# Second edge layer: bias products over 128 rows with zeros, the output's two first, and a last block of edges of 256 columns

## The diff under test

The tiles `rows`, `ones` and `has_k` get 128 partitions in place of four. The rows from the fifth on are zero, and so add nothing. VectorE clears `rows` once in the first edge layer, and `has_k` once at the start of the second; the loads of `has_k` wait for that. The output's bias is added by two matmuls of 512 columns, which come ahead of the twelve products of the block, in place of four of 256 columns, one ahead of each tile's three. The last block is computed on `wide(k)`, its first 256 columns, by all engines, and its per-tile work on two tiles.

```diff
-        has_k = sb("e1_has_k", [4, 2, B], F32R)
+        has_k = sb("e1_has_k", [P, 2, B], F32R)
...
+        def wide(k):
+            return slice(0, tiles(k) * P)
...
+            sp.wait_ge(has_k_clear, 1)
             load_has_k(0)
             load_has_k(1)
...
-                    pe.matmul(pL[:, oc], K.rows[:, 0, oc * P:(oc + 1) * P], has_k[:, k % 2], start=True, stop=False)
+                    pe.matmul(pL[:, oc, wide(k)], K.rows[:, 0, oc * P:(oc + 1) * P], has_k[:, k % 2, wide(k)], start=True, stop=False)
...
-                for j in range(J):
+                for two in range(tiles(k) // 2):
+                    pe.matmul(pM[:, two * 2 * F:(two + 1) * 2 * F].rearrange("p (j f) -> p j f", j=2), K.ones[:],
+                              K.rows[:, 1].rearrange("p (a f) -> p a f", a=1).to_broadcast([P, 2, F]), start=True, stop=False)
+                for j in range(tiles(k)):
                     cols = slice(j * P, (j + 1) * P)
-                    pe.matmul(pY[:, j], K.ones[:], K.rows[:, 1], start=True, stop=False)
-                    last = mm3(pe, pY[:, j], (m2p[0][:, cols], m2p[1][:, cols]), (w3(K.wl_h), w3(K.wl_l)), False, True)
+                    last = mm3(pe, pY[:, j], (m2p[0][:, cols], m2p[1][:, cols]), (w3(K.wl_h), w3(K.wl_l)), False, j % 2 == 1)
...
-                act.activation(hidp[r][0][:], hid[r][:], ACT.Copy).then_inc(hid_hi, 1)
+                act.activation(hidp[r][0][:, :, wide(k)], hid[r][:, :, wide(k)], ACT.Copy).then_inc(hid_hi, 1)
...
+            dve.memset(has_k[:].bitcast(F32), 0.0).then_inc(has_k_clear, 1)
...
-        self.rows, self.ones = sb("rows", [4, 2, F], F32R), sb("ones", [4, P], F32R)
+        self.rows, self.ones = sb("rows", [P, 2, F], F32R), sb("ones", [P, P], F32R)
```

More of the change, by code:

```diff
@@ L44, in __init__ @@
         assert self.NB % 2 == 0 and self.NP % 2 == 1 and self.EB % 2 == 1 and self.EB >= 5
-        assert self.ET == 2 * self.NP and (self.NB * B - nodes) % J == 0
+        assert self.ET == 2 * self.NP and (self.NB * B - nodes) % J == 0 and self.tail_tiles % 2 == 0
 def mm3(pe, out, lhs, rhs, first, last):
@@ L452, in _ @@
             dve.memset(K.ones[:].bitcast(F32), 1.0)
+            then(dve.memset(K.rows[:].bitcast(F32), 0.0))
             then(dve.tensor_scalar(out=keep_l[:], in0=K.part[0:4], scalar1=2.0, scalar2=None, op0=ALU.is_ge))
@@ L465, in _ @@
             for n in range(2):
-                then(dve.scalar_tensor_tensor(out=K.rows[:, n], in0=rows_h[:, n], scalar=keep_h[:, 0:1],
+                then(dve.scalar_tensor_tensor(out=K.rows[0:4, n], in0=rows_h[:, n], scalar=keep_h[:, 0:1],
                                               in1=rows_l[:, n], op0=ALU.mult, op1=ALU.add))
@@ L1140, in edges1 @@
             sem(n) for n in ("m1_done", "m1_on", "m1_hi", "m1_lo", "m2_done", "m2_on", "m2_hi", "m2_lo"))
+        has_k_clear = sem("has_k_clear")
         y_done, u_done, st_done, mv_done, v_done, rs_done, nb_done, o_done = (
@@ L1198, in deviations @@
             def deviations(k):
+                some = slice(0, tiles(k))
                 pool.wait_ge(mv_done, k + 1)
-                pool.tensor_scalar(out=nm[:], in0=mv[:, :, 0], scalar1=-1.0, scalar2=None, op0=ALU.mult)
-                pool.tensor_scalar(out=v[:], in0=mv[:, :, 1], scalar1=EPS, scalar2=None, op0=ALU.add).then_inc(v_done, 1)
+                pool.tensor_scalar(out=nm[:, some], in0=mv[:, some, 0], scalar1=-1.0, scalar2=None, op0=ALU.mult)
+                pool.tensor_scalar(out=v[:, some], in0=mv[:, some, 1], scalar1=EPS, scalar2=None, op0=ALU.add).then_inc(v_done, 1)
                 pool.wait_ge(v_done, k + 1)
-                pool.tensor_tensor(out=rs[:], in0=v[:], in1=K.minus_half[:, 0:J], op=ALU.pow).then_inc(rs_done, 1)
+                pool.tensor_tensor(out=rs[:, some], in0=v[:, some], in1=K.minus_half[:, some], op=ALU.pow).then_inc(rs_done, 1)
                 pool.wait_ge(rs_done, k + 1)
-                pool.tensor_tensor(out=nb[:], in0=nm[:], in1=rs[:], op=ALU.mult).then_inc(nb_done, 1)
+                pool.tensor_tensor(out=nb[:, some], in0=nm[:, some], in1=rs[:, some], op=ALU.mult).then_inc(nb_done, 1)
             def store(k):
@@ L1248, in relation @@
                         blk = REL + (r * C + ic) * C + oc
-                        last = mm3(pe, pR[:, oc], (K.wl_h[:, blk], K.wl_l[:, blk]), (xt[0][:, ic], xt[1][:, ic]),
+                        last = mm3(pe, pR[:, oc, wide(k)], (K.wl_h[:, blk], K.wl_l[:, blk]), (xt[0][:, ic, wide(k)], xt[1][:, ic, wide(k)]),
                                    ic == 0, ic == C - 1)
@@ L1263, in second_layer @@
                             blk = REL + (r * C + ic) * C + oc
-                            last = mm3(pe, pL[:, oc], (K.wl_h[:, blk], K.wl_l[:, blk]),
-                                       (hidp[r][0][:, ic], hidp[r][1][:, ic]), False, r == 1 and ic == C - 1)
+                            last = mm3(pe, pL[:, oc, wide(k)], (K.wl_h[:, blk], K.wl_l[:, blk]),
+                                       (hidp[r][0][:, ic, wide(k)], hidp[r][1][:, ic, wide(k)]), False,
+                                       r == 1 and ic == C - 1)
                     last.then_inc(m_done, 1)
@@ L1278, in gates @@
                         blk = IH + ic * GATES * C + g * C + oc
-                        last = mm3(pe, pG[:, oc], (K.wl_h[:, blk], K.wl_l[:, blk]), (aggp[0][:, ic], aggp[1][:, ic]),
-                                   ic == 0, ic == C - 1)
+                        last = mm3(pe, pG[:, oc, wide(k)], (K.wl_h[:, blk], K.wl_l[:, blk]),
+                                   (aggp[0][:, ic, wide(k)], aggp[1][:, ic, wide(k)]), ic == 0, ic == C - 1)
                     last.then_inc(gate_done, 1)
@@ L1286, in mlp1 @@
                 for ic in range(C):
-                    last = mm3(pe, pG[:, 0], (K.wl_h[:, M1 + ic], K.wl_l[:, M1 + ic]), (hnp[0][:, ic], hnp[1][:, ic]),
-                               ic == 0, ic == C - 1)
+                    last = mm3(pe, pG[:, 0, wide(k)], (K.wl_h[:, M1 + ic], K.wl_l[:, M1 + ic]),
+                               (hnp[0][:, ic, wide(k)], hnp[1][:, ic, wide(k)]), ic == 0, ic == C - 1)
                 last.then_inc(m1_done, 1)
@@ L1292, in mlp2 @@
                 pe.wait_ge(m1_lo, k + 1)
-                mm3(pe, pG[:, 1], (K.wl_h[:, M2], K.wl_l[:, M2]), (m1p[0][:], m1p[1][:]), True, True).then_inc(m2_done, 1)
+                mm3(pe, pG[:, 1, wide(k)], (K.wl_h[:, M2], K.wl_l[:, M2]), (m1p[0][:, wide(k)], m1p[1][:, wide(k)]), True,
+                    True).then_inc(m2_done, 1)
             def mlp3(k):
@@ L1331, in turned_hi @@
                     act.wait_ge(rel_done, C * 2 * k)
-                act.activation(xt[0][:], pX[:], ACT.Copy).then_inc(xt_hi, 1)
+                act.activation(xt[0][:, :, wide(k)], pX[:, :, wide(k)], ACT.Copy).then_inc(xt_hi, 1)
             def relation_hi(k, r):
@@ L1345, in message @@
                         act.wait_ge(summed, C * (k - 1) + cc + 1)
-                    act.activation(msg[:, k % 2, cc], pL[:, cc], ACT.Relu).then_inc(msg_done, 1)
+                    act.activation(msg[:, k % 2, cc, wide(k)], pL[:, cc, wide(k)], ACT.Relu).then_inc(msg_done, 1)
             def sum_hi(k):
@@ L1352, in sum_hi @@
                     act.wait_ge(summed, C * k + cc + 1)
-                    act.activation(aggp[0][:, cc], msg[:, k % 2, cc], ACT.Copy).then_inc(agg_hi, 1)
+                    act.activation(aggp[0][:, cc, wide(k)], msg[:, k % 2, cc, wide(k)], ACT.Copy).then_inc(agg_hi, 1)
             def gates(k, g, func):
@@ L1359, in gates @@
                     act.wait_ge(gate_done, C * (GATES * k + g) + cc + 1)
-                    act.activation(gate[g][:, cc], pG[:, cc], func,
+                    act.activation(gate[g][:, cc, wide(k)], pG[:, cc, wide(k)], func,
                                    bias=K.gate_b[:, g * C + cc:g * C + cc + 1]).then_inc(gate_on, 1)
@@ L1366, in first_mlp @@
                     act.wait_ge(m2_done, k)
-                act.activation(m1p[0][:], pG[:, 0], ACT.Relu, bias=K.m_b[:, 0:1]).then_inc(m1_hi, 1)
+                act.activation(m1p[0][:, wide(k)], pG[:, 0, wide(k)], ACT.Relu, bias=K.m_b[:, 0:1]).then_inc(m1_hi, 1)
                 if k >= 1:
                     act.wait_ge(m1_lo, k)
-                act.activation(m1[:], pG[:, 0], ACT.Relu, bias=K.m_b[:, 0:1]).then_inc(m1_on, 1)
+                act.activation(m1[:, wide(k)], pG[:, 0, wide(k)], ACT.Relu, bias=K.m_b[:, 0:1]).then_inc(m1_on, 1)
             def second_mlp(k):
@@ L1375, in second_mlp @@
                     act.wait_ge(y_done, k)
-                act.activation(m2p[0][:], pG[:, 1], ACT.Relu, bias=K.m_b[:, 1:2]).then_inc(m2_hi, 1)
+                act.activation(m2p[0][:, wide(k)], pG[:, 1, wide(k)], ACT.Relu, bias=K.m_b[:, 1:2]).then_inc(m2_hi, 1)
                 if k >= 1:
                     act.wait_ge(m2_lo, k)
-                act.activation(m2[:], pG[:, 1], ACT.Relu, bias=K.m_b[:, 1:2]).then_inc(m2_on, 1)
```

(45 more changed lines are left out.)

## What the kernel has to compute

```python
def edge_nn(x, W, b):
    h = relu(x @ W.T + b)
    return relu(h @ W.T + b)
msgs = where(rel == r, edge_nn(S, W_rel[r], b_rel[r]), ...)     # two relations
agg = segment_sum(msgs, dst, n_nodes)
i, f, g, o = split(agg @ W_ih.T + b_ih + b_hh, 4)
c = sigmoid(i) * tanh(g)
hn = sigmoid(o) * tanh(c)
x = relu(hn @ W1.T + b1)
x = relu(x @ W2.T + b2)
y = x @ W3.T + b3
out = layernorm(feat + y)
```

## Where the time went without the edit

| what | value |
|---|---|
| median of 3 runs | 2319.26 us (2314.6 to 2322.12) |
| profiled execution: its own time | 2319.4 us |
| profiled execution: span | 2317.6 us |
| TensorE busy, 1720 to 1900 us | 180.00 of 180 us, granted clock 1.00 |
| VectorE, ScalarE, GpSimd busy, the same 180 us | 121.18, 105.49, 114.45 us |
| TensorE busy, 2100 to 2240 us | 140.00 of 140 us, granted clock 0.98 |
| TensorE busy, 2260 to 2280 us | 15.07 of 20 us, granted clock 0.91 |
| TensorE busy, 2280 to 2300 us | 10.43 of 20 us, granted clock 0.50 |
| TensorE busy, 2300 to 2318 us | 0.00 us |

### Its profile

One profiled execution on the slowest core, in us unless ns is written; L12 is line 12 of the kernel. 1 busy time (PEld: TensorE's weight loads), 2 busy tenths in 40 slices (PEclk: granted clock), 3 DMA queues, 4 the chain that ended last, 5 costly groups with the idle time before them and its releaser, 6 DMA issues. The chain is left out here.

```text
span 2317.6 us, 29544 instructions
## 1 busy us (share of the span) xinstructions
PE 1687.7 (73%) x7615; PEld 1318.4 (57%) x7615; DVE 1674.6 (72%) x3360; ACT 1374.9 (59%) x1983; POOL 1331.2 (57%) x1204
## 2 busy tenths in 40 slices
PE   3646569999979888973333333333999999999994
PEld 2434458888856556652322222223777777777773
DVE  2646546666669888988999999993666666666662
ACT  1323325556757667756888888882565555555552
POOL 5535057750018882006999999996466666655642
PEclk8878779999989999985555555556999999999996
DMA  9999679998869999969999999985111111111110
GB/s 342 367 350 350 224 200 343 341 347 290 288 229 325 339 338 363 322 218 369 401 399 399 403 398 399 400 346 195 36 53 55 58 60 60 58 56 53 49 39 21
DMA packets 171831, 572.69 MB, mean 247 GB/s; under 512 B 27441, under 2 KB 50583, under 8 KB 170322
## 3 DMA queue, kind: packets, MB, share of 16 engines
q1 hardware_dynamic: 123282, 445.99, 50.6%
q0 software_dynamic: 47136, 73.04, 13.4%
q10 hardware_dynamic: 1344, 52.84, 6.0%
HBM read 332.27 MB, written 295.04 MB: 271 GB/s over the span
## 5 line engine op out<-in xcount | busy, mean ns | idle before, releaser
L967 PE MATMUL d_pN<-k_ident,d_r 128*128 128x128 f32 x784 | 192.6, 427 | 336.4 <-ACT d_r L982 335.7
L967 PEld LDWEIGHTS d_pN<-k_ident,d_r 128*128 128x128 f32 x784 | 153.8, 224 | 375.1 <-issue 343.9
L499 DVE BATCH_NORM_STATS2 k_stats<-d_pH 128x512 f32 (+1 forms) x392 | 253.1, 687 | 102.4 <-PE d_pH L52 100.8
L990 ACT ACTIVATE d_o<-d_u,d_nb,d_rs 128x256 f32<-128x256 f32 x392 | 203.6, 590 | 81.2 <-POOL d_nb L1026 81.2
L1033 POOL TENSOR_TENSOR d_u<-d_x,k_base 128x1024 f32<-128x1024 f32 x98 | 230.8, 2355 | 14.7 <-DVE d_x L1058 9.5
L589 POOL DMA_INDIRECT scratch_y<-k_sums,k_target x98 | 151.2, 1543 | 122.9 <-POOLq L61 68.7
L50 PE MATMUL d_pH<-d_r_h,k_w_h 128*128 128x512 f32 x392 | 164.4, 419 | 56.4 <-DVE d_r_l L828 28.0
L779 ACT ACTIVATE d_r<-d_h,d_coef 128x512 f32<-128x512 f32 x196 | 149.2, 809 | 84.6 <-DVE d_r_l L828 39.8
L636 ACT ACTIVATE d_y_h<-d_pT 128x1024 fp32r<-128x1024 f32 x98 | 100.5, 1025 | 158.7 <-PE d_pT L605 158.7
L810 POOL DMA_INDIRECT scratch_y<-k_sums,k_target x98 | 169.4, 1729 | 33.7 <-issue 19.4
L529 POOL TENSOR_TENSOR bn_rstd<-bn_var,k_minus_half 128x2 f32<-128x2 f32 x2 | 1.5, 728 | 322.5 <-DVE bn_var L516 322.5
(11 more groups left out here) (199 smaller groups left out, 5077.1 us busy)
## 6 DMA issues: line engine op xcount, KB each, us to landing
d_y<-scratch_y SPq DMA_DIRECT2D x196, 512.0 KB, 7.1
scratch_h<-d_h SPq DMA_DIRECT2D x196, 512.0 KB, 7.8
d_h<-scratch_h SPq DMA_DIRECT2D x196, 512.0 KB, 6.8
scratch_y<-in_x ACTq DMA_DIRECT2D x25, 2000.0 KB, 12.2
scratch_x<-d_x SPq DMA_DIRECT2D x97, 512.0 KB, 8.0
out<-d_o SPq DMA_DIRECT2D x97, 512.0 KB, 7.7
attr<-in_attr_t SPq DMA_DIRECT2D x25, 512.0 KB, 26.3
bases<-in_bases_t SPq DMA_DIRECT2D x25, 512.0 KB, 23.4
```

The source lines that it names most:

```text
L499: return dve.bn_stats(out, psum)
L967: last = pe.transpose(pN[b][:, j, cc * P:(cc + 1) * P], r[:, b, cc, j * P:(j + 1) * P], K.ident[:])
L990: last = act.activation(o[:, q, j], u[:, q, j], ACT.Identity, bias=nb[:, q, J + j:J + j + 1], scale=rs[:, q, J + j:J + j + 1])
```

## Measured

The kernel now needs 3.0% less time.

| what | before | after |
|---|---|---|
| median | 2319.51 us | 2249.02 us (2244.55 to 2250.06) |
| ratio to before | | 0.9695, 95% interval 0.9674 to 0.9716 |
| profiled execution: its own time, span | 2319.4, 2317.6 us | 2248.79, 2247.0 us |

The kernel is 70.5 us faster; the two profiled spans differ by 70.6 us, and the stage of the change holds all of it: its first bias product of the second relation layer starts at 1608.78 us before and at 1608.97 us after.

What follows compares the result with a forecast made beforehand. TensorE was taken to bound the stage. Savings of 38 us (output layer), 20 (second relation layer), 10 and 6 (last block) sum to 74 us, kept at 71 for uncovered waits: 2248 us, 2237 to 2266 us in 8 of 10 cases.

Steps and rivals of the forecast that it cites:

- TensorE bounds the steady part: Steady part of the stage: TensorE busy every microsecond, other engines about two thirds or less, so work leaving its queue shortens the span.
- 2.4 us less in a round: 1.6 in the output layer and 0.8 in the second relation layer: Output layer saves 1.6 us in 24 blocks, 38 us; second relation layer about 0.4 us twice in 25 blocks, 20 us.
- The two-first order: Output layer: two bias products of 512 columns at 0.23 us with twelve at 0.12 us, 1.9 us instead of 3.48.
- The narrow last block: 10 us of products and 6 us of copies: Last block: some 95 products fall from 0.23 to 0.12 us, 10 us; copies in the drain halve, 6 us.
- A round 2.4 us shorter uncovers waits for copies, put at 3 us: Shorter rounds may uncover some waits for copies, so the summed saving of 74 us is cut to 71 us.
- 58, 16 and minus 3: Rows (38 us output layer, 20 us second relation layer), last block (10 us products, 6 us copies), and uncovered waits for copies.
- The way to a slower kernel, a lower clock with a denser TensorE,: Granted clock falls to 0.50 for about four rounds, adding some 100 us: about 2345 us; chance of slower 0.02.
- The two clears: Clearing the padded tiles costs 1 to 2 us, on a path with room.

## Looking back

### Why the time fell by as much as was forecast

The main cause is the passage between bias products that use four rows of the array and their neighbours that use 128: about 0.39 us for each visit, six visits in each round of the pipeline. With the rows filled up with zeros to 128 and nothing else changed (but for the clears that this needs), the kernel took 2255.7 us against 2322.4 for the kernel before beside it, a ratio of 0.971, where the whole change has 0.9695; the stage itself shrank from 708.9 to 641.4 us. With the rows put back to four alone, the changed kernel took 2269.2 us and its round 25.62 us in place of 24.38; it still passes fewer times than the kernel before, since its two output products stand side by side.

**TensorE bounds the steady part.** Right: in the kernel before it was busy in every microsecond of it, and a round of the pipeline fell from 26.77 to 24.38 us with its work.

**2.4 us less in a round: 1.6 in the output layer and 0.8 in the second relation layer.** Right: 26.77 minus 24.38 is 2.39. The output layer went from 3.35 to 1.90 us and the gap ahead of it from 0.32 to 0.24, together 1.53; the forecast had put the layer at 3.48, four times a tile of 0.87, but the fourth tile takes 0.77. The second relation layer gave 0.86. The Trainium skill, page TensorEngine Tiling, section Key Properties, says that a change of the tiling mode drains TensorE. The traces agree, and price it: about 0.39 us for going in and out at the full clock. The same page's section Available Configurations knows parts of 32 and 64 rows beside the whole; the runs agree in that 64 rows cost what four do (rounds of 25.58 and 25.62 us) and 96 cost nothing (24.44). The weight load is no longer with 128 rows than with four (187 to 190 ns against 181), but its place differs: for four and 64 rows it starts only with its own product, for 96 and 128 one product ahead.

**The two-first order.** The forecast counted it in with the rows and gave it no saving of its own. With full rows the output layer takes 1.89 us in the old order and 1.90 in the new one.

**The narrow last block: 10 us of products and 6 us of copies.** Nearly right: with the last block wide again its part of the run was 14.7 us longer, 12.7 of them behind the last second relation layer, where TensorE's busy time differs by 9.9 us, and 2.0 in the round of its first relation layer.

**A round 2.4 us shorter uncovers waits for copies, put at 3 us.** This step was mis-sized, and its mechanism was another. In eight rounds TensorE stood still for up to 1.2 us, and the round was 0.7 to 1.5 us longer than 24.38 us: 11.2 us in sum, and 0.5 us more in five rounds that were about 0.1 us long. The wait is for ScalarE's copy of the first gate's second half. It had not been hidden before: in the kernel before that copy started 0.11 us behind the start of the output layer in every round. What came late, by up to 3.7 us behind the end of the product in its row, was TensorE's own signal that the product is done. Such late signals stand in all four kernels with 96 or 128 rows and the gathers of source rows, in 10 to 14 of 20 rounds. They stand in none of the three kernels with four or 64 rows and the same gathers, and not in the changed kernel without these gathers from the third block on, which took 2240.8 us. So the full rows brought them on together with the gathers; how stays open.

**Not in the forecast: four low stretches of the clock.** In four rounds of the kernel before the granted clock fell to 0.50, the lower level, behind an output layer with its four passages, though the trace shows TensorE as busy; each cost 1.6 us, 6.4 in sum. They are gone from the steady part after the change, and when the changed kernel has four or 64 rows, so that it passes once in that layer. That the four passages bring the clock down fits this, and is not shown beyond it: the other 18 full rounds of the kernel before passed as often, and their clock stayed at the upper level.

**The sum.** The rows give 22 rounds times 2.39 us, 52.6, and 8.2 us at both ends of the stage (1.2 ahead of the first output layer, 7.0 behind the start of the 23rd, by the kernel with the rows alone); the narrow block 15.4 by the same comparison; the clock 6.4; the late rounds take 11.7: 70.9 us, against 70.8 by which the stage shrank. The forecast had 58, 16 and minus 3, 71 us. That it hit the total to a microsecond is in part luck: the clock's 6.4 us and the 2.8 us more from the rows, which it did not have, came near to cancelling the 8.7 us by which the waits were larger.

**The way to a slower kernel, a lower clock with a denser TensorE,** did not come: the granted clock of the steady part was 0.98 before (2100 to 2240 us) and 1.00 after. The two clears took 0.9 and 0.5 us on VectorE; the first bias product starts 0.2 us later than before, which is less than that start differs from kernel to kernel.

### What to carry to other kernels

Look at the distance between starts, not at durations, wherever a product of few rows stands among full ones: a bias of four rows cost about 0.4 us at each visit here, and filling its operands up with zeros to 96 or 128 rows took that away for the price of a clear. If the rows must stay few, put such products next to one another, so that one passage serves them all. When a stage on TensorE shrinks, look in the new trace whether the other engines still get its signals on time: here some came late that had never been late before.

### What was not expected of the hardware

- 96 rows behave as 128 do and 64 as four do: 0.24 us against 0.42 us from a bias product's start to the next, where all have 512 columns.
- The weight load of a bias product of four or 64 rows starts only with the product itself (both at 2007.80 us in the kernel before); with 96 or 128 rows it starts one product ahead (2006.78 for the product at 2007.00 in the changed kernel).
- The granted clock fell to half while the trace shows no idle time of TensorE, right behind four passages (1973.0 us in the kernel before).
- TensorE's signal that a product is done came up to 3.7 us behind the end of the product in its row (1671.85 to 1675.55 us), and ScalarE's copy waited for it. Such signals came late only in kernels in which GpSimd gathered source rows and the bias products had 96 or 128 rows.
